# Attention's last product: one 128-row matmul with a block diagonal g in place of two of 49 rows

## The chip, the cores and the metric

The kernel runs on one core of a Trainium2 chip. The metric is the device time of one execution in microseconds (us). A core has a matrix engine (TensorE, PE in the profile, its weight loads PEld), VectorE (DVE), ScalarE (ACT), GpSimd (POOL) and SyncE (SP), which here starts transfers. Each works through its own list of instructions in order, and they wait for one another by semaphores.

## The reference, cut to what matters

The input is 16 samples of 32 x 32 positions with 48 channels. A convolutional part of 18 layers comes first, and takes most of the time. Its result is then read as 16 samples of 1024 tokens with 48 channels, and goes through attention without a softmax and a small quantised network:

```python
t = _to_tokens(x)
t = t + _L1_attn_ref(_ln_t(t), L1_attn_Wqkv, L1_attn_bqkv, L1_attn_Wff, L1_attn_bff)
t = t + _L1_ffn_ref(_ln_t(t), L1_ffn_W1, L1_ffn_b1, L1_ffn_W2, L1_ffn_b2)
...
attn = jnp.einsum('bhnd,bhmd->bhnm', q, k) * D ** (-0.5)
y = jnp.einsum('bhnm,bhmd->bhnd', attn, v)
...
return y @ Wff + bff
```

Since there is no softmax, all of attention for one sample is one matrix: with n the normalised tokens and a column of ones beside them (49 columns), the output is n times a 49 x 48 matrix g, which is worked out from n transposed times n (the gram matrix) and the weights. The change concerns the product of n and g alone.

## The kernel before, in words

The convolution runs until about 1065 us of the span. What follows, `attention_and_ffn`, works on one sample at a time in 20 turns; in each turn five stages work on five consecutive samples (`NORM_1`, `ATTEND`, `NORM_2`, `EXPAND`, `REDUCE`). The order of the instructions on each engine is the order in which the code of a turn is written; nothing is reordered by a planner.

A sample's 1024 tokens lie on 128 partitions in 8 groups of 128, called spots. The names that matter:

- `norm` holds the normalised tokens of a sample, each spot padded to 64 columns (48 channels, a one, 15 zeros). `norm_t` is its transpose, made by TensorE in `norm_ps` (L1077) and copied by ScalarE (L875): rows 0 to 63 belong to the even spots, rows 64 to 127 to the odd ones, in 4 column blocks of 128.
- `small` is a bank of PSUM for the gram matrix (L1068), its product with the value weights (L1085) and the sum over the heads (L1110).
- `gmat` (`g` in the code) is the 49 x 48 matrix, copied from `small` with the bias by VectorE twice (L961), to rows 0 to 48 and rows 64 to 112, since a matmul needs both operands on the same rows.
- `mixed` (L1139) is the product: 8 matmuls of 49 rows, stationary operand `norm_t` of a spot (128 columns), moving operand `g` (48 columns). Even spots go to one bank of `mixed`, odd spots to the other. Operands are float32, and the profile shows two TensorE instructions for every such matmul, so 16 in a sample.
- `res` (`normed(s)`) is the running residual; VectorE adds `mixed` to it (L984, semaphore `t2`).

Around `mixed` TensorE's list has, in a steady turn: `y_ps` (L1123), two matmuls of `h_ps` (L1037), `mixed`, two more of `h_ps`, the gram matrix (L1068), the transposes (L1077), and then, after ScalarE has copied the gram matrix (L870), the product L1085. Before the matmuls of `mixed`, TensorE waits for `norm_t`, `g`, and the addition L984 of the sample before, which frees the two banks. In the first turns, matmuls without a use (`keep_warm`, L1015, on `y_ps`) fill TensorE's gaps. ScalarE takes `h_ps` away (L853) and makes half of the activations (L858); VectorE makes the other half (L921), casts them (L928), and takes the moments (L898) and normalises (L907, L978).

`gpsimd` zeroes some tiles ahead of the first turn, and counts them in `zeroed`; `sync` waits for that count before it loads the bias.

Of the kernel before, what the change touches and what calls it, by code (L numbers as in the profile page):

```python
# [20 lines left out]
ALU = mybir.AluOpType  # L21
# [3 lines left out]
P = 128  # L25
# [646 lines left out]
def attention_and_ffn(nc, ctx, conv, warm_w, warm_x, xa, xb, raw, w_in, bff, out):  # L672
# [29 lines left out]
    norm_8, eye_8 = sb("norm_8", [P, 2, SPOTS, PAD], F8), sb("eye_8", [P, P], F8)  # L702

    norm_t = sb("norm_t", [P, 2, TOKENS // 2])
    gram, spread_v, g = sb("gram", [AUG, 2, AUG]), sb("spread_v", [AUG, 2, HEADS, CH]), sb("gmat", [P, 2, CH])
    x_q = sb("x_q", [P, 2, TOKENS // 2], F8)
    h_16, h_b = sb("h_16", [HH, 2, 2, TOKENS], F16), sb("h_b", [HH, 2, 2, TOKENS], F16)
    h_q = sb("h_q", [HH, 2, 2, TOKENS], F8)
# [54 lines left out]
        return tok[:, s % KEPT]  # L763

    def sync(sp):
        sp.wait_ge(S["zeroed"], 6)
        sp.dma_start(g_bias[CH:AUG, :], bff.rearrange("(a n) -> a n", a=1)).then_inc(S["bff_in"], 16)

        for t in turns():
            if t.has(REDUCE):  # L770
                s, k = t.i - REDUCE, t.slot(REDUCE)
                sp.wait_ge(S["o"], s + 1)
                dst = out[s].rearrange("(R r) (C c) h -> r R C (c h)", r=2, c=2)
                for r in range(2):
                    sp.dma_start(dst[r], o[:, k, :, :].rearrange("p (C r c) h -> p r C (c h)", C=2, r=2)[:, r]).then_inc(stored[k], 16)

        sp.wait_ge(stored[0], 32 * BATCH // 2)
        sp.wait_ge(stored[1], 32 * BATCH // 2)

    def gpsimd(pool):  # L780

        pool.wait_ge(conv["sa_done"], STEPS // 2)
        nc.gpsimd.memset(w1_t[:, :, :], 0.0).then_inc(S["zeroed"], 1)
        nc.gpsimd.memset(g_bias[:, :], 0.0).then_inc(S["zeroed"], 1)
        nc.gpsimd.memset(half_power[:, :], -0.5).then_inc(S["zeroed"], 1)
        nc.gpsimd.memset(norm[:, :, :, CH:AUG], 1.0).then_inc(S["zeroed"], 1)
        nc.gpsimd.memset(norm[:, :, :, AUG:PAD], 0.0).then_inc(S["zeroed"], 1)
        nc.gpsimd.memset(norm_8[:, :, :, CH:PAD], 0.0).then_inc(S["zeroed"], 1)
        pool.wait_ge(S["zeroed"], 6)

        def inverse_root(s, k, which):

            pool.wait_ge(V["spread"][which], s + 1)
            nc.gpsimd.tensor_tensor(rstd[:, k, which, :], spread[:, k, which, :], half_power[:, :], ALU.pow).then_inc(V["rstd"][which], 1)

        for t in turns():
            if t.has(NORM_1):
                inverse_root(t.i - NORM_1, t.slot(NORM_1), 0)
            if t.has(NORM_2):
                s, k = t.i - NORM_2, t.slot(NORM_2)  # L800
                pool.wait_ge(V["moments"][1], SPOTS // 2 * (s + 1))
                nc.gpsimd.tensor_tensor(centred[:, k, 1, :, :], normed(s),
                                        moments[:, k, 1, :, 1].unsqueeze(2).to_broadcast([P, SPOTS, CH]), ALU.subtract).then_inc(V["centred"][1], 1)
                inverse_root(s, k, 1)
            if t.has(NORM_2):
                s, k = t.i - NORM_2, t.slot(NORM_2)
                pool.wait_ge(V["centred"][1], s + 1)
                pool.wait_ge(V["rstd"][1], s + 1)
                nc.gpsimd.tensor_tensor(norm_8[:, k, :, 0:CH], centred[:, k, 1, :, :],
                                        rstd[:, k, 1, :].unsqueeze(2).to_broadcast([P, SPOTS, CH]), ALU.mult, saturate=False).then_inc(V["norm"][1], 1)  # L810
            if t.has(REDUCE):
                s, k = t.i - REDUCE, t.slot(REDUCE)
                pool.wait_ge(S["y_b"], s + 1)

                if s >= 2:
                    pool.wait_ge(stored[k], 32 * (s // 2))
                nc.gpsimd.tensor_tensor(o[:, k, :, :], normed(s), y_b[:, k, :, :], ALU.add).then_inc(S["o"], 1)
# [99 lines left out]
    def vector(dve):  # L917
        def add_bias(s, k, half):
            cols = slice(half * 512, half * 512 + 512)
            dve.wait_ge(S["h_16"], 4 * s + 2 * half + 1)  # L920
            nc.vector.tensor_scalar(h_b[:, k, 0, cols], h_16[:, k, 0, cols], b1_q[:, 0:1], 0.0, ALU.add, ALU.max).then_inc(S["h_b0"], 1)  # L921

        def quantise(s, k, half):

            cols = slice(half * 512, half * 512 + 512)
            dve.wait_ge(S["h_b0"], 2 * s + half + 1)
            dve.wait_ge(S["h_b1"], 2 * s + half + 1)
            nc.vector.tensor_copy(h_q[:, k, :, cols], h_b[:, k, :, cols], saturate=False).then_inc(S["h_q"], 1)  # L928

        def biases():  # L930

            dve.wait_ge(w_in, 16 * Weights.LOADS)
            nc.vector.tensor_copy(b1_8[:, :], b1_raw[:, :], saturate=False).then_inc(S["bias"], 1)
            nc.vector.tensor_copy(b2_8[:, :], b2_raw[:, :], saturate=False).then_inc(S["bias"], 1)
            dve.wait_ge(S["bias"], 2)
            nc.vector.tensor_copy(b1_q[:, :], b1_8[:, :]).then_inc(S["bias"], 1)
            nc.vector.tensor_copy(b2_q[:, :, :], b2_8[:, :].unsqueeze(1).to_broadcast([P, SPOTS, CH])).then_inc(S["bias"], 1)
            dve.wait_ge(S["bias"], 4)

        for t in turns():  # L940
            if t.has(REDUCE):
                add_bias(t.i - REDUCE, t.slot(REDUCE), 1)
            if t.has(NORM_1) and t.i > 0:
                dve.wait_ge(S["tok"], t.i + 1)
                take_moments(t.i, t.slot(0), 0)
                variance(dve, t.i, t.slot(0), 0)
            if t.has(NORM_2):
                dve.wait_ge(S["t2"], t.i - NORM_2 + 1)
                take_moments(t.i - NORM_2, t.slot(NORM_2), 1)
                variance(dve, t.i - NORM_2, t.slot(NORM_2), 1)  # L950
            if t.has(REDUCE):
                quantise(t.i - REDUCE, t.slot(REDUCE), 1)
            if t.has(NORM_1) and t.i > 0:
                centre(t.i, t.slot(0), 0)
            if t.has(ATTEND):
                s, k = t.i - ATTEND, t.slot(ATTEND)
                if s == 0:
                    dve.wait_ge(S["bff_in"], 16)
                dve.wait_ge(S["g_ps"], s + 1)
                for odd in range(2):  # L960
                    nc.vector.tensor_tensor(g[odd * PAD:odd * PAD + AUG, k, :], small[0:AUG, 384:384 + CH], g_bias[:, :], ALU.add).then_inc(S["g"], 1)  # L961
            if t.i == 0:
                biases()
            if t.has(REDUCE):
                s, k = t.i - REDUCE, t.slot(REDUCE)
                if t.since(REDUCE, 1):

                    dve.wait_ge(S["o"], s)
                dve.wait_ge(S["y_16"], s + 1)
                nc.vector.tensor_tensor(y_b[:, k, :, :], y_16[:, k, :, :], b2_q[:, :, :], ALU.add).then_inc(S["y_b"], 1)  # L970
            if t.has(EXPAND):
                add_bias(t.i - EXPAND, t.slot(EXPAND), 0)
            if t.has(NORM_1):
                s, k = t.i, t.slot(0)

                dve.wait_ge(V["rstd"][0], s + 1)
                dve.wait_ge(V["centred"][0], s + 1)
                nc.vector.tensor_tensor(norm[:, k, :, 0:CH], centred[:, k, 0, :, :],  # L978
                                        rstd[:, k, 0, :].unsqueeze(2).to_broadcast([P, SPOTS, CH]), ALU.mult).then_inc(V["norm"][0], 1)
            if t.has(ATTEND):  # L980
                s, k = t.i - ATTEND, t.slot(ATTEND)
                dve.wait_ge(S["mixed"], s + 1)
                by_parity = normed(s).rearrange("p (j e) c -> p e j c", e=2)
                nc.vector.tensor_tensor(by_parity, by_parity, mixed[:, :, 0:SPOTS // 2 * CH].rearrange("p e (j c) -> p e j c", c=CH), ALU.add).then_inc(S["t2"], 1)  # L984
            if t.has(EXPAND):
                quantise(t.i - EXPAND, t.slot(EXPAND), 0)

# [23 lines left out]
    def tensor(pe):  # L1011
# [37 lines left out]
        for t in turns():  # L1049
# [78 lines left out]
            if t.has(ATTEND):  # L1128
# [2 lines left out]
                    keep_warm(y_ps[:, :], 3)  # L1131
                pe.wait_ge(S["norm_t"], s + 1)
                pe.wait_ge(S["g"], 2 * s + 2)
                if t.since(ATTEND, 1):

                    pe.wait_ge(S["t2"], s)
                for j in range(SPOTS):
                    rows, cols = slice(j % 2 * PAD, j % 2 * PAD + AUG), slice(j // 2 * P, j // 2 * P + P)
                    done = nc.tensor.matmul(mixed[:, j % 2, j // 2 * CH:(j // 2 + 1) * CH], norm_t[rows, k, cols], g[rows, k, :], start=True, stop=True)  # L1139
                done.then_inc(S["mixed"], 1)  # L1140
            if t.has(EXPAND):
                s, k = t.i - EXPAND, t.slot(EXPAND)
# [81 lines left out]
```

## Time and profile before

| what | us |
|---|---|
| median of 3 runs (1222.27 to 1224.41) | 1224.15 |
| the profiled execution | 1224.47 |
| its span | 1222.1 |
| TensorE busy in the span | 1174.7 |
| VectorE busy | 1007.8 |
| ScalarE busy | 928.9 |
| GpSimd busy | 922.4 |

The profile is one execution. Its span runs from its first instruction to its last, and 2.4 us of the measured time lie outside it. Of TensorE the trace shows for each instruction when it began and a modelled end, which includes the time until its results have come out; consecutive matmuls overlap in these records. The granted clock is 1.00 when TensorE gets its full 2.4 GHz, 0.50 when it gets 1.2 GHz. The stretch of attention that this document looks at lies between 1065 and 1222 us.

### The profile page before, as it was taken

How to read it: one execution, taken by the hardware profiler on the slowest of the kernel's cores; microseconds unless marked ns; L12 is line 12 of the kernel's file. 1: busy time of each engine (PE TensorE's matmuls, PEld its weight loads, DVE VectorE, ACT ScalarE, POOL GpSimd, SP SyncE). 2: the span in 40 equal slices, each digit the busy share in tenths (PEclk: the TensorE clock that was granted, in tenths of full speed). 3: DMA queues.
4: the chain of work that ended last, by engine and by line, in shares of the span. 5: the costliest groups of instructions: out<-in, count | busy, mean ns of one | idle time of the engine just before them, and what ended most of it. 6: DMA issues, size and time to landing. Idle time of an engine off the chain costs nothing. (4 is left out here: it accounts for less than half of the span.)

```text
span 1222.1 us, 18638 instructions
## 1 busy us (share of the span) xinstructions
PE 1174.7 (96%) x5841; PEld 927.8 (76%) x5841; DVE 1007.8 (82%) x2106; ACT 928.9 (76%) x1878; POOL 922.4 (75%) x920
## 2 busy tenths in 40 slices
PE   3699999999999999999999999999999999999996
PEld 2577888888878878778888888888878787676764
DVE  1678888888888888888888888888888888858885
ACT  1678788887887878878878878788788887637775
POOL 3377787777877777778778778777789898748784
PEclk9889999999999999999999999999999999989987
DMA  9124444444444444400445344444334442000111
GB/s 215 33 52 130 113 121 104 104 126 111 124 106 104 119 115 113 120 1 1 129 113 120 105 104 120 113 121 113 103 105 128 106 118 63 1 2 21 27 28 33
DMA packets 88413, 112.58 MB, mean 92 GB/s; under 512 B 25579, under 2 KB 75132, under 8 KB 88316
## 3 DMA queue, kind: packets, MB, share of 16 engines
q1 hardware_dynamic: 87052, 107.26, 34.5%
q0 software_dynamic: 1264, 4.15, 1.3%
q8 instruction: 47, 0.77, 0.3%
q14 instruction: 50, 0.41, 0.1%
HBM read 57.89 MB, written 53.48 MB: 91 GB/s over the span
## 5 line engine op out<-in xcount | busy, mean ns | idle before, releaser
L322 ACT ACTIVATE hidden<-hidden,shift,scale 128x256 f32<-128x256 f32 x864 | 430.5, 538 | 179.1 <-DVE shift L450 179.1
L505 POOL TENSOR_TENSOR scale<-power,half_power 128x6 f32<-128x6 f32 x144 | 190.9, 1326 | 162.0 <-DVE power L441 162.0
L456 DVE TENSOR_TENSOR g_l<-hidden,g_h 128x512 fp32r<-128x512 f32 x432 | 294.2, 681 | 2.9 <-ACT g_h L332 2.9
L435 DVE BATCH_NORM_STATS2 stats<-hidden 128x6 f32<-128x512 f32 x432 | 283.9, 684 | 0.6 <-PE hidden L589 0.6
L332 ACT CAST g_h<-hidden 128x512 fp32r<-128x512 f32 x432 | 253.5, 587 | 21.8 <-ACT hidden L322 0.4
L512 POOL TENSOR_TENSOR xb_hl<-xb,xb_hl 64x512 fp32r<-64x512 f32 (+1 forms) x168 | 190.4, 1139 | 71.5 <-DVE shift L450 45.3
L519 POOL TENSOR_TENSOR xa_l<-xa,xa_h 128x512 fp32r<-128x512 f32 (+1 forms) x168 | 192.1, 1150 | 11.3
L601 PE MATMUL switched<-g_h,w2a_h 128*128 128x512 f32 x432 | 173.8, 402 | 5.0 <-ACT g_h L332 3.9
L610 PE MATMUL switched<-g_l,w2b 128*128 128x512 f32 x432 | 173.0, 400 | 0.5
L608 PE MATMUL switched<-g_h,w2b 128*128 128x512 f32 x432 | 171.9, 398 | 0.0
L602 PE MATMUL switched<-g_h,w2a_l 128*128 128x512 f32 x432 | 171.9, 398 | 0.0
L589 PE MATMUL hidden<-xa_h,w1a_l 128*128 128x512 f32 x432 | 171.1, 396 | 0.7 <-DVE xb L372 0.7
L589 PE MATMUL hidden<-xb_hl,w1b_h 128*128 128x512 f32 x432 | 171.0, 396 | 0.0
L589 PE MATMUL hidden<-xb_hl,w1b_l 128*128 128x512 f32 x432 | 170.9, 396 | 0.0
L589 PE MATMUL hidden<-xa_l,w1a_h 128*128 128x512 f32 x432 | 170.8, 395 | 0.0
L589 PE MATMUL hidden<-xa_h,w1a_h 128*128 128x512 f32 x432 | 170.8, 395 | 0.0
L613 PE MATMUL switched<-g_l,w2a_h 128*128 128x512 f32 x432 | 125.4, 399 | 0.0
L528 POOL TENSOR_SCALAR keep_a<-xa,sig_a,cb_a 128x512 f32<-128x512 f32 (+1 forms) x168 | 121.9, 728 | 0.7 <-POOL scale L505 0.7
L528 POOL TENSOR_SCALAR keep_b<-xb,sig_b,cb_b 64x512 f32<-64x512 f32 (+1 forms) x168 | 120.6, 720 | 0.0
L450 DVE TENSOR_TENSOR shift<-shifted,scale 128x6 f32<-128x6 f32 x144 | 23.9, 166 | 111.1 <-POOL scale L505 111.1
L601 PEld LDWEIGHTS switched<-g_h,w2a_h 128*128 128x128 f32 x432 | 81.3, 188 | 37.2 <-ACT g_h L332 13.4
L428 DVE TENSOR_TENSOR part_b<-keep_b,switched 64x512 f32<-64x512 f32 x144 | 97.7, 679 | 12.1 <-PE switched L610 4.5
(136 smaller groups left out, 1850.4 us busy)
## 6 DMA issues: line engine op xcount, KB each, us to landing
swap<-new_a SPq DMA_DIRECT2D x64, 512.0 KB, 2.8
xa<-swap SPq DMA_DIRECT2D x128, 192.0 KB, 3.2
swap<-new_b SPq DMA_DIRECT2D x64, 256.0 KB, 3.5
xb<-swap SPq DMA_DIRECT2D x64, 192.0 KB, 4.0
xa<-swap SPq DMA_DIRECT2D x64, 128.0 KB, 3.5
xb<-swap SPq DMA_DIRECT2D x64, 64.0 KB, 3.7
tok<-in_x_dram SPq DMA_DIRECT2D x32, 96.0 KB, 3.3
out_dram<-o SPq DMA_DIRECT2D x32, 96.0 KB, 2.3
```

The costliest lines, as they stand in the source:

```text
L322: nc.scalar.activation(hidden[:, k, t, :].rearrange("p (l b) -> p b l", b=2)[:, b], hidden[:, k, t, :].rearrange("p (l b) -> p b l", b=2)[ ...
L332: nc.scalar.copy(g_h[:, k, t, :], hidden[:, k, t, :]).then_inc(S["gh"], 1)
L435: nc.vector.bn_stats(stats[:, k, t, :, :].rearrange("p b s -> p (b s)"), hidden[:, k, t, :]).then_inc(S["stat"], 1)
L456: nc.vector.tensor_tensor(g_l[:, k, t, :], hidden[:, k, t, :], g_h[:, k, t, :].bitcast(F32), ALU.subtract).then_inc(S["gl"], 1)
L505: nc.gpsimd.tensor_tensor(scale[:, st.slot(), :], power[:, st.slot(), :], half_power[:, :], ALU.pow).then_inc(S["rstd"], 1)
L512: last = nc.gpsimd.tensor_tensor(like(xb_hl[PB:P, k, :], layout, i), by_group(xb, st.pair(ahead), k, layout, i), like(xb_hl[0:PB, k, :].bi ...
L519: last = nc.gpsimd.tensor_tensor(like(xa_l[:, k, :], layout, i), by_group(xa, st.pair(ahead), k, layout, i), like(xa_h[:, k, :].bitcast(F3 ...
L528: last = nc.gpsimd.tensor_scalar(like(kept[:, st.slot(), :], layout, i), by_group(x_, st.pair(), st.slot(), layout, i), sig[:, u:u + 1], c ...
L589: last = nc.tensor.matmul(hidden[:, k, t, :], of(w, u)[:, t * P:(t + 1) * P], x_[:, k, :], start=i == 0, stop=i == len(passes) - 1)
L601: nc.tensor.matmul(switched[:, 0, :], of(w2a_h, u)[:, t, :], g_h[:, k, t, :], start=t == 0, stop=False)
L602: nc.tensor.matmul(switched[:, 0, :], of(w2a_l, u)[:, t, :], g_h[:, k, t, :], start=False, stop=False)
L610: done = nc.tensor.matmul(switched[:, 1, :], both[:, t, :], g_l[:, k, t, :], start=False, stop=t == KT - 1)
```

## The change

The two copies of `g` are written as the two blocks of a block diagonal matrix of 128 rows and 96 columns: rows 0 to 48 by columns 0 to 47, rows 64 to 112 by columns 48 to 95. GpSimd zeroes the rest once, ahead of the first turn, with one more MEMSET that `zeroed` counts. A matmul then takes all 128 rows of `norm_t` and gives an even and an odd spot at once: 4 matmuls (8 instructions) of 96 columns in place of 8 (16 instructions) of 48. All 8 spots of a sample lie side by side in one bank of `mixed`; even samples use one bank, odd samples the other, so TensorE waits for the addition of the sample before the last, not of the last. VectorE's addition reads one bank straight through.

```diff
-    gram, spread_v, g = sb("gram", [AUG, 2, AUG]), sb("spread_v", [AUG, 2, HEADS, CH]), sb("gmat", [P, 2, CH])
+    gram, spread_v, g = sb("gram", [AUG, 2, AUG]), sb("spread_v", [AUG, 2, HEADS, CH]), sb("gmat", [P, 2, 2 * CH])
...
-        sp.wait_ge(S["zeroed"], 6)
+        sp.wait_ge(S["zeroed"], 7)
...
-        pool.wait_ge(S["zeroed"], 6)
+        nc.gpsimd.memset(g[:, :, :], 0.0).then_inc(S["zeroed"], 1)
+        pool.wait_ge(S["zeroed"], 7)
...
-                    nc.vector.tensor_tensor(g[odd * PAD:odd * PAD + AUG, k, :], small[0:AUG, 384:384 + CH], g_bias[:, :], ALU.add).then_inc(S["g"], 1)
+                    nc.vector.tensor_tensor(g[odd * PAD:odd * PAD + AUG, k, odd * CH:(odd + 1) * CH], small[0:AUG, 384:384 + CH], g_bias[:, :], ALU.add).then_inc(S["g"], 1)
...
-                by_parity = normed(s).rearrange("p (j e) c -> p e j c", e=2)
-                nc.vector.tensor_tensor(by_parity, by_parity, mixed[:, :, 0:SPOTS // 2 * CH].rearrange("p e (j c) -> p e j c", c=CH), ALU.add).then_inc(S["t2"], 1)
+                nc.vector.tensor_tensor(normed(s), normed(s), mixed[:, k, 0:SPOTS * CH].rearrange("p (j c) -> p j c", c=CH), ALU.add).then_inc(S["t2"], 1)
...
-                if t.since(ATTEND, 1):
-
-                    pe.wait_ge(S["t2"], s)
-                for j in range(SPOTS):
-                    rows, cols = slice(j % 2 * PAD, j % 2 * PAD + AUG), slice(j // 2 * P, j // 2 * P + P)
-                    done = nc.tensor.matmul(mixed[:, j % 2, j // 2 * CH:(j // 2 + 1) * CH], norm_t[rows, k, cols], g[rows, k, :], start=True, stop=True)
+                if t.since(ATTEND, 2):
+
+                    pe.wait_ge(S["t2"], s - 1)
+                for j in range(SPOTS // 2):
+                    done = nc.tensor.matmul(mixed[:, k, j * 2 * CH:(j + 1) * 2 * CH], norm_t[:, k, j * P:(j + 1) * P], g[:, k, :], start=True, stop=True)
```

On TensorE's list in a steady turn, between the two pairs of `h_ps`, the 8 matmuls of 49 rows (`gmat` is g, the waits are named in brackets) give way to 4 of 128 rows:

```order
 L1037 MATMUL h_ps<-x_q,w_t 96x512 [waits z_w_done,z_h_16,z_x_q]
 L1037 MATMUL h_ps<-x_q,w_t 96x512 [waits z_h_16,z_w_done]
-L1139 MATMUL mixed<-gmat,norm_t 128x48 [waits z_t2,z_g,z_norm_t]
-L1139 MATMUL mixed<-gmat,norm_t 128x48 x7
+L1138 MATMUL mixed<-gmat,norm_t 128x96 [waits z_t2,z_g,z_norm_t]
+L1138 MATMUL mixed<-gmat,norm_t 128x96 x3
 L1037 MATMUL h_ps<-x_q,w_t 96x512 [waits z_w_done,z_h_16,z_x_q]
 L1037 MATMUL h_ps<-x_q,w_t 96x512 [waits z_h_16,z_w_done]
```

The place among the other instructions stays the same, and every line after it in the code has moved up by one.

## Rows read from the trace of the kernel before

**Rows 1.** Busy time by stretch: engines' busy us and instructions, PEclk, DMA share, GB/s
```profile
1127.00:1133.80 6.80, 6.80 (x52) 5.05 (x49) 4.98 (x18) 4.24 (x8) 4.91 (x5) 0.50 0.14 31
1144.00:1151.00 7.00, 6.82 (x81) 4.87 (x79) 6.05 (x20) 5.60 (x13) 5.76 (x5) 1.00 0.13 30
1181.60:1188.40 6.80, 6.80 (x48) 5.11 (x45) 5.22 (x18) 4.19 (x8) 4.91 (x5) 0.50 0.14 31
```
**Rows 2.** Chain that ended last, in order of time: start, us, what
```profile
1084.54 1.02 PE mixed L1139 x16
...
1191.64 1.02 PE mixed L1139 x16
...
1193.23 0.29 issue
```
**Rows 3.** Timeline of a steady turn: start, us, engine, what, idle before in brackets
```profile
1141.52 0.65 PE L1085 MATMUL small<-value,gram 49*49 49x288 f32 x2 [0.18 <-ACT gram L870]
...
1144.03 0.57 PE L1123 MATMUL y_ps<-w_t,h_q 96*128 96x48 fp8e5 x16
...
1144.42 0.17 PEld L1037 LDWEIGHTS h_ps<-x_q,w_t 128*96 128x96 fp8e5 x2
1144.44 0.61 PE L1037 MATMUL h_ps<-x_q,w_t 128*96 128x512 fp8e5 x2
...
1144.98 0.97 PEld L1139 LDWEIGHTS mixed<-gmat,norm_t 49*128 49x128 f32 x16 [0.40 <-issue]
1144.99 1.10 PE L1139 MATMUL mixed<-gmat,norm_t 49*128 49x48 f32 x16
...
1145.93 0.54 DVE L978 TENSOR_TENSOR norm<-centred,rstd 128x384 f32<-128x384 f32 x1
...
1146.01 0.63 PE L1037 MATMUL h_ps<-x_q,w_t 128*96 128x512 fp8e5 x2
...
1146.39 0.54 DVE L984 TENSOR_TENSOR res<-res,mixed 128x384 f32<-128x384 f32 x1
1146.57 0.81 PEld L1068 LDWEIGHTS small<-norm 128*49 128x49 f32 x16 [0.25 <-DVE norm L978]
...
1146.74 1.04 ACT L853 CAST h<-h_ps 96x512 f16<-96x512 f32 x2
...
1147.43 0.97 PEld L1077 LDWEIGHTS norm_ps<-raw1a,norm 128*128 128x128 f32 x8
...
1148.77 0.66 PE L1085 MATMUL small<-value,gram 49*49 49x288 f32 x2 [0.18 <-ACT gram L870]
```
**Rows 4.** Waits between 1040 and 1222 us: us in total, times, longest
```profile
DVE res L984 <- PE mixed L1139: 3.7, 5, 0.9
```
**Rows 5.** Timeline between 1145.76 and 1145.83 us: the loads of mixed that touch it
```profile
1145.65 0.31 PEld L1139 LDWEIGHTS mixed<-gmat,norm_t 49*128 49x128 f32 x4
```
**Rows 6.** Instructions by tile, ns min/median/max: loads of mixed, then products into small
```profile
L1139 PEld LDWEIGHTS mixed<-gmat,norm_t x256: 182/188/335, 1084.5 to 1200.1; 49*128 49x128 f32 x128
...
L1110 PE MATMUL small<-spread_v,mix_t x192: 205/206/243, 1082.9 to 1197.2; 49*49 49x48 f32 x192
...
L1085 PE MATMUL small<-value,gram x32: 402/408/442, 1080.9 to 1195.7; 49*49 49x288 f32 x32
```
**Rows 7.** Timeline around the first stretch at half clock
```profile
1123.88 0.65 PE L1085 MATMUL small<-value,gram 49*49 49x288 f32 x2 [0.18 <-ACT gram L870]
...
1128.12 1.79 PEld L1139 LDWEIGHTS mixed<-gmat,norm_t 49*128 49x128 f32 x16 [0.78 <-issue]
...
1132.51 1.59 PEld L1077 LDWEIGHTS norm_ps<-raw1a,norm 128*128 128x128 f32 x8
...
1134.22 0.68 PE L1085 MATMUL small<-value,gram 49*49 49x288 f32 x2
```
**Rows 8.** Timeline of the first turns: GpSimd
```profile
1067.90 0.29 POOL L787 MEMSET norm<- 128x240 f32 x1
...
1071.58 1.81 POOL L794 TENSOR_TENSOR rstd<-spread,half_power 128x8 f32<-128x8 f32 x1 [3.14 <-DVE spread L903]
```

## The prediction

> **What bounds the kernel now.** I read the chain that ended last, in order of time, first: before 1065 us it lies in the convolution, which the change does not touch, so all that can change is in the last 157 us. There `mixed` stands on the chain in six of its 16 samples (the first and the last stand in [rows 2]): three in the first turns (1084.54, 1091.29 and 1098.59), where TensorE sets the pace by itself, two at half clock (1128.19 and 1182.56), and the one at 1191.64. The busy time by stretch shows why the two count: TensorE's granted clock is 0.50 from 1127.0 to 1133.8 and from 1181.6 to 1188.4, and there TensorE is busy all of the time, while in a steady turn it has 1.00 [rows 1].
>
> The timeline of a steady turn shows what bounds the other ten [rows 3]. The turn, from one L1085 to the next, takes 1148.77 - 1141.52 = 7.25 us. `mixed` has run by 1146.09 and the second pair of `h_ps` by 1146.64; ScalarE comes to copy that pair only at 1146.74, since its own list keeps it until then. The gram matrix behind it waits not for TensorE but for VectorE's `norm` (0.25 us). And L1085 waits for ScalarE's copy of the gram matrix. So TensorE stands before ScalarE and VectorE there, and whatever `mixed` gives back becomes idle time of TensorE.
>
> The waits say the same from VectorE's side: its addition L984 waited for `mixed` 5 times, 3.7 us in all [rows 4]; in the steady turn shown it began at 1146.39, 0.3 us after `mixed` had ended.
>
> **The change part by part.**
>
> *Half as many matmuls.* By the count of instructions one would halve the block of 1.03 us (1144.98 to 1146.01, when the next group begins). The rows say otherwise. The 16 loads of `mixed` take 0.97 us, and the 8 loads of L1077, which use all 128 rows and 128 columns, take 0.97 us too [rows 3]. One load lasts 0.188 us [rows 6], so 8 of them follow each other every (0.97 - 0.19) / 7 = 0.11 us. If the 16 went one by one, it would be every 0.052 us, and four of them would take 0.188 + 3 x 0.052 = 0.34 us; if two went together every 0.11 us, four would take 0.188 + 0.11 = 0.30. The four loads in the narrow window took 0.31 us [rows 5]. So an even and an odd spot already go through the two halves of the array side by side, and a pair costs what one load of 128 rows costs. The new block has 8 loads of 128 rows and 128 columns, every 0.11 us: 0.97 us as before. Only its last product is longer: from 48 columns to 288 it is (402 - 205) / 240 = 0.82 ns a column [rows 6], so 48 more columns are 0.04 us, once, behind the last load.
>
> *The seams of the block.* What does change is the shape. Add start and length in [rows 3]: `h_ps` ends at 1145.05 and the first load of `mixed` begins at 1144.98, 0.07 us before; `mixed` ends at 1146.09, the next `h_ps` begins at 1146.01, 0.08 before; `h_ps` ends at 1146.64, the load of the gram matrix begins at 1146.57, 0.07 before. At each of these seams one side uses 49 rows or 49 columns of the array and the other more. From `y_ps` to `h_ps` both sides use 96 or 128: there the load begins at 1144.42, 0.18 us before the end at 1144.60. I take the new block, of 128 rows and columns, to join as that one does. Then its entry comes 0.18 - 0.07 = 0.11 us earlier and hides the first load, 0.11 us more; the seam behind it gains 0.10 us where `h_ps` follows, and nothing where the gram matrix with its 49 columns follows, as in the first two samples. Less the 0.04 us, a block between two `h_ps` gains 0.28 us, one before the gram matrix 0.18 us.
>
> What of it counts: in the first turns 0.18 + 0.18 + 0.28 = 0.64 us, since the chain there is TensorE's alone. At half clock a block gains twice 0.28 (its loads take 1.79 us there [rows 7]), but the clock came back at 1133.8, in the midst of L1077 [rows 1, 7]; what is moved ahead then runs at half clock, so about half is kept, 0.28 us in each of two turns, 0.56. The block at 1191.64 gains nothing: behind the `h_ps` that follows it the chain has 0.29 us [rows 2] until the gram matrix, which waits for `norm` in its turn. The other ten are covered by ScalarE and VectorE as shown. Were that cover gone, they would bring 10 x 0.28 = 2.8 us more.
>
> *The wait on the addition.* It now concerns the sample before the last. Before, the addition at 1146.39 was over by 1146.93, and the next block begins more than 5 us later in a turn of 7.25, so that wait never ended last: nothing.
>
> *The addition.* Plain order from one bank for two strided halves, 384 elements either way. `norm`, with the same count and no PSUM, takes 0.54 us as the addition does [rows 3]. I take 0; its bounds, by the nearest rows, are within 0.05 us a sample, and where VectorE has idle time before it, that is hidden.
>
> *The MEMSET of g.* 192 elements a partition, by the row with 240 at most 0.29 us [rows 8], ahead of a wait in which GpSimd idles 3.14 us for VectorE. Nothing; without the cover 0.3 us, once. SyncE's load of the bias now waits for it as well; `gmat` needs the bias only in the second turn, behind a whole sample's statistics and transposes.
>
> *The sum.* 0.64 + 0.56 = 1.2 us off the profiled execution's 1224.47, 1223.3. That execution is 0.32 us above the median of 1224.15, so against the median it is 1223.0.
>
> *The bounds of what the trace does not show*, a matmul of 128 rows with 96 columns: at the best its pace would not be the load's but the product's own, 96 x 0.82 = 0.079 us for 0.11; that is 0.25 us a block, and 0.25 x 3 + 0.25 x 2 = 1.25 us more, 1221.7. At the worst short of a new mechanism, the seams stay as they are and the 0.04 us is added: 3 x 0.04 + 2 x 0.08 = 0.3 us, 1224.4. I take the value between, as its two nearest rows (L1077 for the pace, `y_ps` to `h_ps` for the seam) say.
>
> **The rivals.**
>
> *The seams are not gained* (they belong to the change of number format between fp8 and float32, say, which stays): 1224.4. For it: at the seam that I rely on both sides are fp8. Against it: the seam from the gram matrix to L1077, both float32, in [rows 3]: the loads of the one start at 1146.57 and end at 1147.38, and the other's first only at 1147.43, so no load went ahead there without a change of format either.
>
> *The overlap of load and product is lost.* With the two halves of the array used in turn, a load can go into one half while the other multiplies; with all rows in every instruction it would have to wait for the product. Then each of 8 matmuls costs 0.11 + 0.079 = 0.19 us, 0.63 us more a block; the seams give back 0.2 of it, so 0.43 is left. On the chain that is 3 x 0.43 and at half clock twice 0.43, in all 2.2 us; in nine or ten steady turns the second `h_ps` pair would come 0.43 us later, against some 0.3 us of room before ScalarE needs it, 0.13 x 10 = 1.3 us. Together 3.5 us slower: 1227.6. It decides from the point where the block grows by more than that room. Against it stands L1077: all 128 rows, 128 columns on either side, and still a load every 0.11 us, where load and product one after the other would be 0.11 + 128 x 0.82 ns = 0.21. The Trainium skill (TensorE: Matmul & The Clock Gate, Part 3, What overlaps and what doesn't) says that loads overlap with running matmuls only when the row groups differ, which would make this rival the forecast. The trace of L1077 does not agree.
>
> *The clock falls once more, or once less.* A turn with half clock takes 1134.22 - 1123.88 = 10.34 us [rows 7] for 7.25, 3.1 us more. TensorE is idle a little more in steady turns than before, and the first turns are shorter by 0.6 us, so the falls need not come in the same turns. One more is 1226.1, one less 1219.9. For "the same number": the stretch of a steady turn that holds TensorE's waits, from L1085 to `y_ps`, is not touched by the change.
>
> **How the numbers follow.** The forecast, seams gained and everything else the same, has 0.60, with a range of its own of 1221.7 to 1224.6 (the runs of before lie 2.1 us apart). Seams not gained, 1224.4: 0.17. The product's own pace, 1221.7: 0.04. Overlap lost, 1227.6: 0.05. One fall less, 1219.9: 0.08; one more, 1226.1: 0.06. Changes within 0.2%, 2.4 us, can't be told from none here, so "the same" is 1221.7 to 1226.6. Faster: 0.08, half of 0.04, and 0.06 of the forecast's lower edge, 0.16. Slower: 0.05 and a third of the one more fall, 0.07. The same: 0.77. The range of 1220.9 to 1226.1 leaves out the one fall less, the lost overlap and half of the one more, 0.16.
>
> **What would show it.** Right: 8 loads of `mixed` in about 0.97 us, the first of them 0.18 us or more before the end of `h_ps`, the steady turn still 7.25 us, and TensorE's idle time before L1068 grown by about 0.3 us. Wrong: loads of `mixed` every 0.19 us; a first load still 0.07 us before the end of `h_ps`; steady turns other than 7.25 us, which would mean that TensorE or VectorE's addition did count there; another number of stretches at half clock.

## The result and the profile after

The changed kernel takes 1218.9 us (median of 8 runs, 1216.02 to 1223.17); the kernel before, in the same session, 1223.22 (8 runs, 1219.61 to 1224.91). The ratio is 0.9970, with a 95% interval of 0.9956 to 0.9984: 1.9 to 5.4 us faster, 3.7 in the middle. The prediction had 1.2 us, 1223.0, with 1220.9 as its lower end.

The first lines of the page of the changed kernel:

```profile
span 1215.0 us, 18383 instructions
## 1 busy us (share of the span) xinstructions
PE 1167.3 (96%) x5713; PEld 925.2 (76%) x5713; DVE 1009.6 (83%) x2106; ACT 929.3 (76%) x1878; POOL 922.3 (76%) x921
```

The 128 instructions that TensorE has less are the 8 of each sample. The profiled span is 7.1 us shorter than before, which must not be read as the gain: 3.3 us of it lie ahead of the first L1085 (1080.9 us before, 1077.6 after), in the convolution and what follows it, where TensorE has the same instructions in both kernels. What the change can reach is the stretch from the first L1085 to the end of the span, called the attention part below: 1222.1 - 1080.9 = 141.2 us before and 1215.0 - 1077.6 = 137.4 after.

A steady turn of the changed kernel, from its timeline (start, us, engine, line, what, idle before in brackets):

```profile
1101.08 0.17 PEld L1037 LDWEIGHTS h_ps<-x_q,w_t 128*96 128x96 fp8e5 x2
1101.10 0.61 PE L1037 MATMUL h_ps<-x_q,w_t 128*96 128x512 fp8e5 x2
...
1101.34 1.08 PEld L1138 LDWEIGHTS mixed<-gmat,norm_t 128*128 128x128 f32 x8
1101.55 1.03 PE L1138 MATMUL mixed<-gmat,norm_t 128*128 128x96 f32 x8
1101.67 1.07 ACT L854 CAST h<-h_ps 96x512 f16<-96x512 f32 x2
...
1102.37 0.12 PEld L1037 LDWEIGHTS h_ps<-x_q,w_t 128*96 128x96 fp8e5 x1
1102.42 0.86 PE L1037 MATMUL h_ps<-x_q,w_t 128*96 128x512 fp8e5 x2
...
1102.86 0.12 PEld L1037 LDWEIGHTS h_ps<-x_q,w_t 128*96 128x96 fp8e5 x1 [0.37 <-issue]
...
1103.20 0.81 PEld L1068 LDWEIGHTS small<-norm 128*49 128x49 f32 x16 [0.23 <-DVE norm L979]
```

Against [rows 3]: half the loads take about the same time, 1.08 us here for 0.97, and 0.1 us of it passes between the first load and the second, while the `h_ps` ahead still runs; the other loads follow each other every (1.08 - 0.10 - 0.19) / 7 = 0.11 us. The first load begins 0.37 us before the end of `h_ps` (1101.34 against 1101.10 + 0.61), where it was 0.07; the load of the `h_ps` behind begins 0.21 us before the end of `mixed`, where it was 0.08. From the first `h_ps` to the second it is now 1102.42 - 1101.10 = 1.32 us, before 1146.01 - 1144.44 = 1.57. But the second load of that pair stands idle for 0.37 us and begins at 1102.86, 0.12 us after ScalarE has copied the pair ahead (1101.67 + 1.07), on which TensorE's list has it wait (`z_h_16`). The pair takes 0.86 us for 0.63, and the gram matrix then waits for VectorE's `norm` as before, 0.23 us for 0.25. So nearly all of the 0.25 us became idle time inside the second pair of `h_ps`, none of it idle time ahead of the gram matrix.

The first turns and a turn at half clock, from the chain that ended last, in order of time (start, us, what):

```profile
1081.23 0.89 PE mixed L1138 x8
...
1087.85 0.86 PE mixed L1138 x8
...
1094.97 0.86 PE mixed L1138 x8
...
1109.46 1.65 PE mixed L1138 x8
1111.12 0.80 PE h_ps L1037 x2
1111.92 0.86 PE small L1068 x16
1112.78 1.09 PE norm_ps L1077 x8
```

The block of the first turns is 0.13 to 0.16 us shorter on the chain than the 1.02 of [rows 2], and the first two turns, from L1085 to L1085, take 6.61 and 6.60 us for 6.75. At 1109.46 the block runs at half clock. But the gram matrix behind it takes 0.86 us and the transposes 1.09: full speed. Before, on the chain through the turn at 1128.19, they took 1.50 and 1.71 us. The busy time by stretch shows it (stretch, its length, busy us and instructions of PE, PEld, DVE, ACT and POOL, then PEclk, DMA share, GB/s); first the kernel before:

```profile
1127.00:1130.40 3.40, 3.40 (x29) 2.35 (x26) 1.77 (x6) 2.26 (x4) 3.26 (x4) 0.50 0.02 5
1130.40:1133.80 3.40, 3.40 (x24) 2.70 (x23) 3.21 (x13) 1.98 (x4) 1.65 (x2) 0.50 0.26 58
```

and the changed kernel:

```profile
1108.30:1111.70 3.40, 3.40 (x21) 2.50 (x17) 1.91 (x6) 2.38 (x5) 3.26 (x4) 0.50 0.02 5
1111.70:1115.10 3.40, 3.40 (x30) 2.35 (x29) 3.33 (x14) 2.73 (x6) 1.65 (x2) 1.00 0.26 58
```

A stretch at half clock inside a steady turn, a fall for short, lasted 6.8 us before, here 3.4. The turn with it, from L1085 to L1085, takes 8.36 us for 10.34. That is what the prediction did not have.

### The profile page after: what moved, and what is told of

Its sections match the earlier page's. It is cut to its first block and busy times, and to the rows that moved or that the text cites. A ratio compares the mean times of both kernels' runs of the same rounds, so it can differ in the third digit from the quotient of the medians.

```text
span 1215.0 us, 18383 instructions
## 1 busy us (share of the span) xinstructions
PE 1167.3 (96%) x5713; PEld 925.2 (76%) x5713; DVE 1009.6 (83%) x2106; ACT 929.3 (76%) x1878; POOL 922.3 (76%) x921
```

## The experiments

Time differences here are a few tenths of a per cent, and single executions of one kernel lie 5 us and more apart. So each kernel was timed in five rounds beside the kernel before, and of each profile the attention part and the falls in turns that have `mixed` were read. The diffs show the operands that change; VectorE's addition, which then reads what the matmuls leave, is left out of them. The expectations state attention parts for the old kernel that are 1 to 2 us too small; counted like the others, its first profile has 141.2.

**Both kernels again.** The edit is none.

> The kernel before once more, to see how far two executions of the same kernel lie apart, and where. Theory S (the change is worth what its seams give, about 1.2 us, and the rest of the 3.7 us is chance): ratio 1.000, and its attention part, from the first L1085 to the end of the span, 139 to 140 us, but 2 us or more to either side is possible. Theory C (the seams, and besides the falls of the clock last half as long because the new block keeps the array busier): the attention part is 139 to 141 us, and each fall of the clock in a steady turn lasts 6.8 us, as in the first profile. Theory R (the convolution runs differ by chance, and that is all that is behind what the seams don't explain): the time up to the first L1085 differs from the first profile's by 1 to 3 us.

Ratio 1.0005 (0.9992 to 1.0018); attention part 142.5 us; both falls 6.8 us.

> The changed kernel once more. Theory S: ratio 0.999, the attention part 138 to 139 us. Theory C: ratio 0.997, the attention part 135.5 to 137 us, and falls of the clock in steady turns of 3.4 us, each such turn 8.3 to 8.6 us long instead of 10.3. Theory R: ratio anywhere between 0.997 and 1.000, with falls of either length.

Ratio 0.9974 (0.9959 to 0.9990); attention part 138.8 us; three falls, all of 3.4 us, turns of 8.89, 8.60 and 8.47 us. The time up to the first L1085 differs by 1 to 3 us between profiles of the same kernel, as theory R says, but in both pairs of profiles the attention parts stand apart by some 3.8 us (a third profile of the changed kernel, below, has 139.9). So the gain is neither chance nor the seams alone.

**The new matmuls in one bank**, with the old wait:

```diff
-                if t.since(ATTEND, 2):
-                    pe.wait_ge(S["t2"], s - 1)
+                if t.since(ATTEND, 1):
+                    pe.wait_ge(S["t2"], s)
...
-matmul(mixed[:, k, j * 2 * CH:(j + 1) * 2 * CH]
+matmul(mixed[:, 0, j * 2 * CH:(j + 1) * 2 * CH]
```

> The new matmuls with the old wait: all samples in one bank of mixed, and TensorE waits for the addition of the sample just before. All theories of mine expect the time of the changed kernel (within 0.5 us in the attention part), since no block waited for that addition. The rival, that the second bank carries the gain: ratio 1.000 and TensorE's block waiting for DVE's addition.

Ratio 0.9977 (0.9964 to 0.9990); attention part 139.1 us, one fall of 6.8 and one of 3.4 us. Within what the changed kernel does: the second bank carries nothing that can be measured.

**The second buffer alone**, with the old matmuls: each sample gets its own half of both banks, and the wait is the new one.

```diff
-matmul(mixed[:, j % 2, j // 2 * CH:(j // 2 + 1) * CH]
+matmul(mixed[:, j % 2, (k * 4 + j // 2) * CH:(k * 4 + j // 2 + 1) * CH]
```

> The old matmuls in pairs, each sample in its own half of both banks, and TensorE waits for the addition of the sample before the last: the second buffer alone. Theories S, T and C: no effect, ratio 1.000, attention part 141 to 143 us, falls of 6.8 us, first turns of 6.75 us. The rival that the buffer counts: ratio below 0.9985 and the first turns below 6.75 us.

Ratio 1.0010 (0.9999 to 1.0021), attention part 142.5 us, both falls 6.8 us, first turns 6.75 us. The wait that the change loosens cost nothing. With the run before, this leaves the shape of the matmuls.

**The old pairs with 96 columns**: g gets 96 columns as in the changed kernel, the rest stays.

```diff
-g[odd * PAD:odd * PAD + AUG, k, :]
+g[odd * PAD:odd * PAD + AUG, k, odd * CH:(odd + 1) * CH]
...
-matmul(mixed[:, j % 2, j // 2 * CH:(j // 2 + 1) * CH]
+left = (1 - j % 2) * CH + j // 2 * 2 * CH
+matmul(mixed[:, j % 2, left:left + 2 * CH]
```

> The old 16 half-array instructions in pairs, old banks and old wait, but each of 96 columns (a spot's 48 and 48 zeros of the block diagonal g): the products of a block last twice as long beside the same loads, with the old seams. Theory S: no gain, the block 0.04 us longer: ratio 1.000, attention part 139 to 140.5 us, falls of 6.8 us. Theory C: falls of 3.4 us as in the changed kernel, without the 0.6 us of the first turns: attention part 136.5 to 138 us, ratio 0.998.

Ratio 0.9997 (0.9985 to 1.0009), attention part 142.3 us, first turns 6.79 us. Two stretches of 3.4 us at the first fall of this kernel:

```profile
1129.70:1133.10 3.40, 3.40 (x24) 2.22 (x21) 2.34 (x7) 2.26 (x4) 3.26 (x4) 0.50 0.00 0
1133.10:1136.50 3.40, 3.40 (x24) 2.73 (x23) 3.33 (x14) 1.98 (x4) 1.65 (x2) 0.50 0.25 58
```

Both at 0.50: 6.8 us, and so was the other fall. Theory C, that longer products alone bring the clock back, fell at this length of product.

**The new matmuls with 48 columns**: the new seams, the old length of the products. This kernel leaves out the odd spots' results.

```diff
-matmul(mixed[:, k, j * 2 * CH:(j + 1) * 2 * CH], norm_t[:, k, j * P:(j + 1) * P], g[:, k, :]
+matmul(mixed[:, k, j * CH:(j + 1) * CH], norm_t[:, k, j * P:(j + 1) * P], g[:, k, 0:CH]
```

> The new matmuls of 128 rows, with the new seams, but only the first 48 columns of g, as much streaming as before (the odd spots' results are left out; the addition takes the even ones twice). Theory T (the falls last half as long because the shorter block, with its seams gone, lets the second pair of h_ps into the first 3.4 us at half clock): falls of 3.4 us, attention part 136.5 to 139 us, ratio 0.997. Theory C in a weaker form (the longer streaming of the 96 columns is needed as well): falls of 6.8 us, attention part 140 to 141 us, ratio 0.999, with the 0.6 us of the first turns alone.

Ratio 0.9997 (0.9984 to 1.0010), attention part 140.9 us. This is the run that tells most, since one of its falls met the turn at the same point as the changed kernel's first one. Its timeline, TensorE alone:

```profile
1186.05 1.07 PE L1037 MATMUL h_ps<-x_q,w_t 128*96 128x512 fp8e5 x2
1186.91 1.78 PE L1138 MATMUL mixed<-gmat,norm_t 128*128 128x48 f32 x8
1188.49 1.05 PE L1037 MATMUL h_ps<-x_q,w_t 128*96 128x512 fp8e5 x2
1189.48 1.57 PE L1068 MATMUL small<-norm 128*49 128x49 f32 x16
```

and its stretches:

```profile
1186.00:1189.40 3.40, 3.40 (x19) 2.38 (x15) 2.09 (x7) 2.50 (x5) 3.26 (x4) 0.50 0.00 0
1189.40:1192.80 3.40, 3.40 (x25) 3.19 (x24) 3.37 (x8) 1.74 (x4) 1.85 (x3) 0.50 0.25 58
```

beside the timeline of the changed kernel:

```profile
1108.39 1.07 PE L1037 MATMUL h_ps<-x_q,w_t 128*96 128x512 fp8e5 x2
1109.26 1.86 PE L1138 MATMUL mixed<-gmat,norm_t 128*128 128x96 f32 x8
1110.91 1.01 PE L1037 MATMUL h_ps<-x_q,w_t 128*96 128x512 fp8e5 x2
1111.85 0.93 PE L1068 MATMUL small<-norm 128*49 128x49 f32 x16
```

From the first `h_ps` to the gram matrix it is 3.43 and 3.46 us: the same instructions in the same places. With 96 columns the gram matrix then runs at full speed, with 48 it takes 1.57 us at half clock. PE's busy share says nothing here, it is 3.40 of 3.40 in both, since the records of consecutive matmuls overlap. So theory T, that the shorter block is enough, fell too: with the new seams alone both falls lasted 6.8 us, and the ratio of this kernel bounds what they are worth by themselves: 0.4 us, between 2.0 gained and 1.2 lost.

**A filler in the idle time of the steady turns**, in the changed kernel:

```diff
-                if t.i < REDUCE:
-                    keep_warm(y_ps[:, :], 1)
+                if t.i > REDUCE:
+                    pe.wait_ge(S["y_16"], t.i - REDUCE)
+                keep_warm(y_ps[:, :], 1)
```

> The changed kernel with one matmul without a use (512 columns, on y_ps) ahead of L1085 in every turn, where TensorE idles for ScalarE's copy, and not only in the first ones. If what TensorE does in that stretch decides whether the clock falls, one or two of the two or three falls go: attention part 135 to 137 us, ratio 0.995. If not, or if the matmul of 0.21 us does not fit into the idle time of about 0.3 us: falls as in the changed kernel, turns up to 0.2 us longer, ratio 0.997 to 0.999.

Ratio 0.9985 (0.9972 to 0.9999), attention part 141.2 us; two falls still, of 6.8 and 3.4 us, and turns up to 7.8 us. It did not keep the clock up, and steady turns with the matmul and its wait for the copy of `y_ps` are up to 0.5 us longer; that the kernel as a whole is slower than the changed one is not shown, since the intervals overlap. Whether more of it, elsewhere, would keep the clock up was not tried.

**128 columns**: g of the changed kernel padded with zeros, so that product and load take the same time.

```diff
-matmul(mixed[:, k, j * 2 * CH:(j + 1) * 2 * CH]
+matmul(mixed[:, k, j * P:(j + 1) * P]
```

> The changed kernel with g padded by 32 columns of zeros: 128 columns a matmul, so that the product takes as long as the load of 0.11 us beside it and the array streams all through the block. Theory C+T (it takes both the missing seams and the longer streaming to bring the clock back after 3.4 us): every fall in a steady turn lasts 3.4 us, also where the changed kernel's would have lasted 6.8; attention part 137 to 139 us, the block 0.03 us longer, ratio 0.996 to 0.998. If falls of 6.8 us are as frequent as in the kernel before, the theory falls.

> The changed kernel a third time, for more falls of the clock and a narrower ratio. Theory C+T: most falls in steady turns 3.4 us long, attention part 137 to 139.5 us, ratio 0.9965 to 0.998; no turn in the first three above 6.62 and 7.33 us. If most of its falls last 6.8 us, what stood behind the 3.4 us was chance.

> The changed kernel with 128 columns a matmul once more, beside the plain changed kernel's 0.9970 to 0.9978. Theory C+T: falls in steady turns of 3.4 us, ratio 0.995 to 0.9975, so some 1 us better than the changed kernel, where it still has single falls of 6.8 us. If padding gives nothing: ratio 0.9975 to 0.9985.

The padded kernel: 0.9960 (0.9944 to 0.9976) and 0.9963 (0.9949 to 0.9977), attention parts 137.7 and 137.5 us, all four falls in steady turns 3.4 us. The changed kernel in its third run: 0.9978 (0.9963 to 0.9993), attention part 139.9 us, one fall of 6.8 and one of 3.4. The padded kernel is the fastest that was found; that it beats the changed kernel itself is likely, 1215.5 us for 1218.6 in the session that had both, but the intervals overlap.

**The old pairs with 128 columns**: each of the 16 instructions takes a spot's 48 columns and 80 columns of zeros behind them, with the old banks and the old wait.

> The old half-array instructions in pairs, old seams, with 128 columns each (48 and 80 zeros): the array streams all through the loads, as in the kernel with 128 columns of the new form. If it is streaming alone that brings the clock back, falls of 3.4 us and ratio 0.998; if the second pair of h_ps has to lie in the stretch as well, as theory C+T says (old seams keep it out): falls of 6.8 us, attention part 142 to 143 us, ratio 1.000.

Ratio 0.9983 (0.9971 to 0.9995), attention part 140.2 us, one fall of 6.8 us and, later, one of 3.4:

```profile
1129.60:1133.00 3.40, 3.40 (x32) 2.39 (x28) 2.27 (x7) 2.25 (x4) 3.26 (x4) 0.50 0.00 0
1133.00:1136.40 3.40, 3.40 (x23) 2.52 (x23) 3.33 (x14) 1.98 (x4) 1.64 (x2) 0.50 0.25 58
...
1177.40:1180.80 3.40, 3.40 (x20) 2.02 (x18) 1.91 (x6) 2.25 (x5) 3.26 (x4) 0.50 0.02 5
1180.80:1184.20 3.40, 3.21 (x32) 2.26 (x32) 3.33 (x13) 2.75 (x6) 1.64 (x2) 1.00 0.25 58
```

That was expected by neither theory in full: with the old seams and 128 columns one fall was short and one was not.

All falls in turns with `mixed`, the filler's kernel left aside:

| matmuls | kernels | falls of 6.8 us | of 3.4 us | ratios |
|---|---|---|---|---|
| pairs, 48 columns | before, again, second buffer alone | 6 | 0 | 1.0005, 1.0010 |
| pairs, 96 columns | one | 2 | 0 | 0.9997 |
| pairs, 128 columns | one | 1 | 1 | 0.9983 |
| full rows, 48 columns | one | 2 | 0 | 0.9997 |
| full rows, 96 columns | changed (three profiles), one bank | 2 | 7 | 0.9970, 0.9974, 0.9978, 0.9977 |
| full rows, 128 columns | two profiles | 0 | 4 | 0.9960, 0.9963 |

The falls of a row are those of one profile a kernel, its ratios those of 6 to 12 runs; the ratio follows the column of short falls.

Where a fall meets the turn can matter as well, so falls at one place are worth comparing. In the traces of these kernels eleven falls began 0.03 to 0.26 us ahead of the first `h_ps` of their turn. The eight in kernels with full rows and 96 or 128 columns all lasted 3.4 us; the three in other kernels (pairs with 48, pairs with 128, full rows with 48) all lasted 6.8. So at this place it took both the full rows and the longer products, as theory C+T has it. At other places it is less clear: the short fall of the pairs with 128 columns began 0.20 us after the first `h_ps`, and of the two long falls with full rows and 96 columns one began 0.23 us after it and one 0.78 us ahead of it, where another, 0.74 us ahead, was short.

What a kernel with full rows and 96 columns has over one with full rows and 48 is some 0.2%, about 2.4 us, and what differs in their traces is the length of the products and that of the falls (the addition takes as many elements in both). An old turn with a fall takes 10.3 to 10.8 us, a new one with 96 columns 8.4 to 8.9 where the fall is short, against 7.26. In the first pair of profiles the two turns with a fall are 2.0 and 1.7 us shorter (8.36 for 10.34, 8.62 for 10.35) and the first turns 0.6, 4.3 together; of these the attention part kept 3.8. A long fall now and then takes back more.

## Why the prediction was wrong

- *What bounds the kernel*: right. Steady turns of both kernels take 7.26 to 7.29 us where ScalarE sets the pace and 7.5 where VectorE does, and what TensorE gained there is idle time. Where it idles was forecast wrongly: ahead of the gram matrix the idle time did not grow by 0.3 us (0.23 us for 0.25); it stands inside the second pair of `h_ps`, which waits for ScalarE's copy of the first.
- *Half as many matmuls give nothing by themselves*: right. 8 loads take 1.08 us, 16 took 0.97, and L1138's load has a median of 192 ns for 188 of [rows 6]. The overlap of load and product was not lost: the loads follow each other every 0.11 us, not every 0.19, and the first began 0.37 us before the end of `h_ps`. The rule of the Trainium skill that would have made it the forecast (TensorE: Matmul & The Clock Gate, Part 3, What overlaps and what doesn't) does not hold for these loads.
- *The seams*: right in kind, and nearly in size. The three first turns are 0.14, 0.15 and 0.31 us shorter, 0.60 in all, where 0.64 was the sum. The number format was not the cause, as that rival had it: `h_ps` is fp8 and `mixed` float32 as before, and the wait at the seam went. The Trainium skill (TensorEngine Tiling, Key Properties) says that a change of the tiling mode drains TensorE; the traces agree, with 0.07 us at each seam where one side uses 49 rows or columns, and 0.18 to 0.38, at full clock and where no other engine was waited for, at those from `y_ps` to `h_ps` and between `h_ps` and the new `mixed`, where neither does.
- *The wait, the addition, the MEMSET*: right. The second buffer alone is 1.0010; the addition takes 0.544 us in the median for 0.545; the MEMSET took 0.25 us in a wait of 2.94.
- *The turns at half clock*: the step that failed. The sum took the clock's return as fixed in time ("the clock came back at 1133.8", and so "about half is kept, 0.28 us in each of two turns"). With the new matmuls of 96 columns it came back 3.4 us earlier in 7 of 9 falls, and such a turn is some 2 us shorter. The term of 0.56 us measured 3.2 us in the first pair of profiles, each with two falls (3.8 us of the attention part less 0.6 of the first turns), and some 2 to 3 us by the ratios of the changed kernel (2.7 to 3.7 us, less 0.6).
- *The rivals*: one was a fall more or less; that a fall might be shorter stood nowhere. The number of falls in turns with `mixed` was 2 in all profiles but one, which had 3.
- *The numbers*: the lower end of 1220.9 left out the measured 1218.9. Some of that is the median it was set against: 1224.15 in three runs, 1223.22 in eight, 1221.0 to 1221.6 in later sessions.

What stays open: what starts a fall (all kernels have two or three, at other turns in each execution), why two of nine stayed long with 96 columns, and why longer products and full rows go with short falls at all: the runs show that they do, not by what means. The length also varies without any change: ahead of the first L1085, where TensorE has the same instructions in all kernels, a fall lasted 6.8 us in the first profile of the kernel before and 3.4 in the second.

## What to carry to other kernels

Here two matmuls on the two halves of the array side by side cost as much as one on all of it, since the load of the weights set the pace (16 loads in 0.97 us, 8 in 1.08), so merging them was not worth half the time; what it was worth by itself were the seams to neighbours that use the whole array, 0.14 to 0.31 us a block, and only where TensorE set the pace. Where the profile shows stretches at half clock, their length is not a given: count what a change does to TensorE's work inside such a stretch, and price a shorter and a longer one as cases of their own. And take gains of a few tenths of a per cent from several profiles of the same kernel, stretch by stretch, since the spans of two executions differ by more than the change is worth.

## What was not expected of the hardware

A fall of the clock in the middle of a busy stretch was shorter when the products in it had more columns, with the same loads and the same seams: with full rows, 6.8 us in both falls with 48 columns, 3.4 in seven of nine with 96, and 3.4 in all four with 128, of which 32 are zeros that compute nothing. With the old pairs zeros alone did less: 80 of them made one fall of two short, 48 none of two. In these runs the granted clock of a fall was 0.50 all through and then 1.00 at once, and falls lasted 3.4 or 6.8 us in a steady turn, nothing between.
